# Causal attention of a fused block: scores of two units issued together in the two halves of the rows

### What is the reference?

```python
t = t + _L1_attn_ref(_ln_t(t), W_qkv, b_qkv, W_out, b_out)
...
qkv = inputs @ W_qkv + b_qkv
q, k, v = jnp.split(qkv, 3, axis=2)
attn = jnp.einsum('bhsd,bhtd->bhst', q, k) * scale
causal = jnp.tril(jnp.ones((S, S), dtype=bool))
attn = jnp.where(causal[None, None], attn, -jnp.inf)
attn = jax.nn.softmax(attn, axis=-1)
out = jnp.einsum('bhst,bhtd->bhsd', attn, v)
return out.transpose(0, 2, 1, 3).reshape(B, S, D) @ W_out + b_out
```

### Which lines change?

The units of an image pair run in the order image 0 heads 0, 1, 2, image 1 heads 2, 0, 1, so that each two neighbours have their operands in opposite halves of the rows. For that, `keys_out` puts head 2 of the second image into rows 64 to 127 of `cq2`, by four copies of 256 columns where there were two of 512. `scores` is called for every second unit and issues two units interleaved: first both multiplies of 128 columns, then both of 256, then one mask multiply for each unit that covers both diagonal blocks (256 columns). It waits until the exponentials of the unit two before have been taken, where it waited for the unit three before. The second score multiply no longer carries the start flag.

```diff
@@ -148,6 +148,7 @@
         (_, cqk, cq2, cv, _, cp, cpt, co) = views([
             (CAT,), (2, 2, N), (2, 2, N), (2 * NT, AH, AD + 1), (376,), (2, 3 * P), (2, 3 * P), (NT, D)])
         CU = 2 * AH
+        CORDER = (0, 0), (0, 1), (0, 2), (1, 2), (1, 0), (1, 1)
         CUNITS = PAIRS * CU
 
 
@@ -672,9 +673,9 @@
             def normal(w):
 
                 it, u = divmod(w, CU)
-                b, h = divmod(u, AH)
+                b, h = CORDER[u]
                 dve.wait_ge(c_o, w + 1)
-                if it and h == 0:
+                if it and u % AH == 0:
 
                     dve.wait_ge(o_tr, 2 * it + b - 1)
                 po = ps[:, 5, 0:2 * (AD + 1)].rearrange("p (t c) -> p t c", c=AD + 1)
@@ -914,10 +915,13 @@
                     A.activation(cqk[:, j % 2, 1, :], ps[:, bank, :], ACT.Identity, bias=bcol[:, CKB:CKB + 1])\
                         .then_inc(c_qt, 1)
                 else:
-                    A.activation(cq2[0:AD, j % 2, 0, :], ps[0:AD, bank, :], ACT.Identity, scale=AD ** -0.5,
-                                 bias=bcol[0:AD, CQB + 1:CQB + 2])
-                    A.activation(cq2[0:AD, j % 2, 1, :], ps[AD:P, bank, :], ACT.Identity, bias=bcol[AD:P, CKB + 1:CKB + 2])\
-                        .then_inc(c_qt, 1)
+                    for b in range(2):
+                        rows, cols = slice(AD * b, AD * b + AD), slice(T * b, T * b + T)
+                        A.activation(cq2[rows, j % 2, 0, 0:T], ps[0:AD, bank, cols], ACT.Identity, scale=AD ** -0.5,
+                                     bias=bcol[0:AD, CQB + 1:CQB + 2])
+                        last = A.activation(cq2[rows, j % 2, 1, 0:T], ps[AD:P, bank, cols], ACT.Identity,
+                                            bias=bcol[AD:P, CKB + 1:CKB + 2])
+                    last.then_inc(c_qt, 1)
 
             def exponentials(w):
 
@@ -1271,22 +1275,25 @@
             def scores(w):
 
                 it, u = divmod(w, CU)
-                b, h = divmod(u, AH)
-                if u in (0, 2):
+                if u < 4:
                     pe.wait_ge(c_qt, 3 * it + (2 if u == 0 else 3))
-                if w >= 3:
-                    pe.wait_ge(c_p, w - 2)
-                if h < 2:
-                    rows = slice(AD * h, AD * h + AD)
-                    q, k = cqk[rows, it % 2, 0, :], cqk[rows, it % 2, 1, :]
-                else:
-                    q, k = cq2[0:AD, it % 2, 0, :], cq2[0:AD, it % 2, 1, :]
-                t0 = b * T
-                bank = ps[:, w % 3, :]
-                mm(bank[:, 0:P], q[:, t0:t0 + P], k[:, t0:t0 + P], start=True, stop=False)
-                mm(bank[:, 0:P], identb[:], maskb[:], start=False, stop=True)
-                mm(bank[:, P:3 * P], q[:, t0 + P:t0 + T], k[:, t0:t0 + T], start=True, stop=False)
-                mm(bank[:, 2 * P:3 * P], identb[:], maskb[:], start=False, stop=True).then_inc(c_s, 1)
+                if w >= 2:
+                    pe.wait_ge(c_p, w - 1)
+                two = []
+                for n in range(2):
+                    b, h = CORDER[u + n]
+                    if h < 2:
+                        rows, t0, src = slice(AD * h, AD * h + AD), b * T, cqk
+                    else:
+                        rows, t0, src = slice(AD * b, AD * b + AD), 0, cq2
+                    two.append((src[rows, it % 2, 0, t0:t0 + T], src[rows, it % 2, 1, t0:t0 + T], ps[:, (w + n) % 3, 0:3 * P]))
+                for q, k, bank in two:
+                    mm(bank[:, 0:P], q[:, 0:P], k[:, 0:P], start=True, stop=False)
+                for q, k, bank in two:
+                    mm(bank[:, P:3 * P], q[:, P:T], k, start=False, stop=False)
+                for q, k, bank in two:
+                    mm(bank.rearrange("p (a b) -> p a b", b=P)[:, 0:3:2], identb[:],
+                       maskb[:].unsqueeze(1).broadcast_to([P, 2, P]), start=False, stop=True).then_inc(c_s, 1)
 
             def turning(w):
 
@@ -1349,13 +1356,12 @@
             image_values(0, 3)
             scores(0)
             image_values(1, 4)
-            scores(1)
 
             for w in range(CUNITS):
                 it, u = divmod(w, CU)
                 j, f = it + 1, 2 * PAIRS + it + 1
                 turn, more = u == (1 if it == 0 else 0), j < PAIRS
-                if w + 2 < CUNITS:
+                if w % 2 == 0 and w + 2 < CUNITS:
                     scores(w + 2)
                 if turn:
 
```

### What did one profiled run look like?

How to read it: one execution, slowest core, us unless ns; L and a number is a source line. 1 busy time by engine, 2 the same in 40 slices (tenths; PEclk the granted TensorE clock), 3 DMA queues, 4 the chain that set the end, 5 groups by cost and what they waited for, 6 DMA issues and landing times.

```text
span 956.9 us, 14902 instructions
## 1 busy us (share of the span) xinstructions
PE 872.8 (91%) x5408; PEld 700.7 (73%) x5408; DVE 473.1 (49%) x1013; ACT 459.7 (48%) x937; POOL 180.3 (19%) x257
## 2 busy tenths in 40 slices
PE   2789979888997979999999899998999999998998
PEld 1765766586586658887888659985899669985898
DVE  4887497687757773346555640045201640055001
ACT  5877368458646834325444542434424543433322
POOL 3050022004000012115610340004200340015000
PEclk9999799979987999999999999999999999999999
DMA  7000000001000000001100300000000000000000
GB/s 193 1 27 13 1 11 26 0 0 33 0 1 0 1 27 22 11 12 34 46 1 1 116 1 1 1 17 0 0 0 0 16 0 0 0 16 1 1 1 17
DMA packets 12711, 15.50 MB, mean 16 GB/s; under 512 B 5312, under 2 KB 10560, under 8 KB 12544
## 3 DMA queue, kind: packets, MB, share of 16 engines
q1 hardware_dynamic: 10656, 9.46, 3.2%
q0 software_dynamic: 2016, 5.51, 2.1%
HBM read 13.39 MB, written 1.57 MB: 16 GB/s over the span
## 4 chain that ended last, share of the span: by engine, by line
PE 73%; DVE 16%; issue 6%; ACT 3%; DMA 1%; SPq 0%; DVEq 0%; POOL 0%; ACTq 0%; POOLq 0%
PE ps L221 20%; PE ps L1503 13%; PE ps L1430 6%; PE ps L1518 4%; PE ps L1169 4%; DVE area L273 4%; PE ps L1250 4%; PE ps L1092 3%; PE ps L1072 3%; PE ps L1288 2%; DVE room L577 1%; ACT area L882 1%; PE ps L1052 1%; DVE dstat L742 1%; PE ps L1209 1%
## 5 line engine op out<-in xcount | busy, mean ns | idle before, releaser
L221 PE MATMUL ps<-xs,ws 128*128 128x512 f32 x460 | 128.6, 425 | 13.3 <-DVE xs L500 9.1
L1503 PE MATMUL ps<-area 128*128 128x192 f32 x768 | 127.4, 326 | 0.0
L1503 PEld LDWEIGHTS ps<-area 128*128 128x128 f32 x768 | 124.8, 190 | 2.0 <-issue 0.5
L221 PE MATMUL ps<-ws,wx 128*128 128x512 f32 x480 | 116.2, 397 | 1.3 <-DVE ws L763 1.3
L221 PEld LDWEIGHTS ps<-xs,ws 128*128 128x128 f32 x460 | 88.2, 200 | 32.7 <-issue 8.9
L1020 ACT ACTIVATE area<-ps,bcol 128x512 f32<-128x512 f32 x96 | 65.7, 689 | 86.6 <-PE ps L221 86.6
L221 PEld LDWEIGHTS ps<-ws,wx 128*128 128x128 f32 x480 | 89.2, 188 | 22.8 <-DVE ws L763 3.0
L774 DVE TENSOR_TENSOR area<-ps,area 128x384 f32<-128x384 f32 x32 | 17.9, 558 | 177.8 <-PE ps L1503 177.8
L882 ACT ACTIVATE area<-ps,nm 112x196 f32<-112x196 f32 (+1 forms) x240 | 85.8, 442 | 33.6 <-DVE nm L608 33.6
L412 POOL TENSOR_TENSOR area<-area,dstat 128x512 f32<-128x512 f32 x32 | 33.0, 1042 | 273.8 <-DVE dstat L739 273.8
L608 DVE TENSOR_REDUCE nm<-ps 112x4 f32<-112x784 f32 (+1 forms) x72 | 62.8, 876 | 37.1 <-PE ps L1072 28.0
(11 more groups left out here) (171 smaller groups left out, 1423.8 us busy)
## 6 DMA issues: line engine op xcount, KB each, us to landing
stage<-in_wall POOLq DMA_DIRECT2D x42, 128.0 KB, 2.4
area<-in_w2e SPq DMA_DIRECT2D x1, 2304.0 KB, 8.4
out<-xres SPq DMA_DIRECT2D x4, 384.0 KB, 2.6
xres<-in_x SPq DMA_DIRECT2D x1, 1152.0 KB, 7.3
area<-in_wall SPq DMA_DIRECT2D x2, 512.0 KB, 6.0
area<-in_w2a SPq DMA_DIRECT2D x1, 576.0 KB, 3.8
room<-in_rel SPq DMA_DIRECT2D x4, 128.0 KB, 5.4
xres<-in_x SPq DMA_DIRECT2D x1, 384.0 KB, 3.2
```

Of the source, the lines that this page charges most:

```text
L221: last = mm(out_, l, r, start=n == 0, stop=n == len(pairs) - 1)
L1503: last = mm(ps[:, 4 + b, s * D:s * D + D], hTd[:, m, b * T + s * P:b * T + s * P + P], w2x[:, e * MC + m, :], start=m == 0, stop=m == MC - 1)
```

### How long did it take before?

| What | Value |
|---|---|
| median of 3 runs | 961.5 us (959.38 to 962.42) |
| profiled execution, its own time | 958.58 us |
| its span | 956.9 us |
| granted TensorE clock, mean of the span | 0.97 |
| TensorE matmul busy | 872.8 us, 91% |
| VectorE busy | 473.1 us, 49% |
| ScalarE busy | 459.7 us, 48% |
| GpSimd busy | 180.3 us, 19% |
| chain that ended last, TensorE's share | 73% |

### What was predicted before the run?

TensorE was taken to set the stage's end: 1.56 us saved for each of 12 pairs, 18.7 us, less 1.5 us and 2.5 us given back, leaves about 15 us; 946.5 us forecast, range 941.5 to 954.0 us.

### Faster or slower?

Change in run time: -1.0%.

| | before | after |
|---|---|---|
| median of 6 runs each | 961.96 us (958.99 to 963.49) | 951.42 us (948.33 to 954.14) |
| ratio, 95% interval | | 0.9896 (0.9871 to 0.9921) |
| profiled execution, its span | 956.9 us | 949.7 us |
| stage of the causal attention, from its first score multiply to the first routing multiply | 434.04 to 530.19: 96.15 us | 436.17 to 521.18: 85.01 us |
| from there to the end of the span | 426.7 us | 428.5 us |

The kernel became faster by 10.5 us, 1.0%. The stage is 11.1 us shorter, and the part behind it 1.8 us longer. The start of the stage differs between executions for reasons ahead of it (434.04 us above, 438.4 us in a second profile of the kernel before), so the stage's own length is the better measure: that second profile gives 96.13 us.

What follows compares the result with a forecast made beforehand.

Steps and rivals of the forecast that it cites:

- 1.16 us forecast: Causal attention's scores on TensorE: a pair of units falls from 2.72 to 1.16 us, 18.7 us over 12 pairs.
- the group that it was scaled by: Windowed attention: four 196-column multiplies in alternating row halves take 0.85 us, four lone ones would take 2.1 us; ratio 0.40.
- the overlap that was named: Score multiplies of a pair, scaled by the windowed attention's alternating row halves: about 0.84 us instead of 2.08 us.
- The single pass for both masks: Masks of a pair: two multiplies instead of four, 0.32 us instead of 0.64 us.
- What was given back: Causal attention stage: 1.5 us at the first exponentials and 2.5 us at the last units taken off the saving.
- The wait of the second pair for the first exponentials: Start of the stage: the first pair's successor waits for the first exponentials; 1.5 us taken off.
- The last units: End of the stage: no projections to fill with, already 2.81 us idle in 15 us; 2.5 us taken off.
- The forecast's strongest way to the other side: Pairs' scores: halves do not overlap, every pair waits 1 us for exponentials; adds 8 us, 969.5 us; slower overall 0.04.

Runs made afterwards that it cites:

- the changed kernel with two reorderings: Changed kernel, first two units' maxima before first values copied out, previous unit's values multiplied before previous pair's output is turned; 949.44 us, ratio to kernel before 0.9869.

### Why was the prediction right, and where its sum was off?

The forecast was 946.5 us, a gain of 15 us; measured were 951.42 us against 961.96 us, a gain of 10.5 us, inside the range of 941.5 to 954.0 us.

**The scores got shorter by what was forecast.** TensorE is the engine that sets the stage's end. Two units held its chain for 2.72 us and hold it for 1.17 us now (1.16 us forecast): 12 x 1.55 us = 18.6 us. The estimate worked since the group that it was scaled by, in the windowed attention, has the same form: eight 64-row passes in a row, halves alternating. That the total agrees does not bear out the reason given for it: the group's 0.85 us is, by estimate, half of eight passes of 0.165 us (0.66 us) and one change from 128-row to 64-row multiplies (0.20 us), so the ratio taken from it held two causes.

**But half of that is not the overlap that was named.** The forecast put the whole fall of the score multiplies down to the two row halves working at once. With both units of a pair (the two that are issued together) put in the same half, so that nothing overlaps, the pair still fell to 1.84 us: 0.88 us of the 1.55 us come from the order, 0.67 us from the overlap. The order matters because each change between a 64-row and a 128-row multiply costs TensorE time: 0.20 us on the way in (two passes of 128 columns take 0.41 us, while their streaming takes 2 x 0.107 us) and 0.10 us on the way out (a mask behind a score multiply takes 0.16 us, a mask behind a mask 0.06 us). The old order (score, mask, score, mask) paid both twice in a unit, four times in a pair; the new one pays them once in a pair, 3 x 0.30 us = 0.9 us less. The weight loads have about these sizes (0.184 us for the 64-row float32 load, 0.097 us for the mask's), and behind a change the load starts together with its multiply (both at 471.11 us), while between multiplies of one height it starts 0.22 us ahead. Whether the load itself or the emptying of TensorE ahead of it takes the time, no run separates. The kernel before, with nothing but this order changed inside a unit, went from 1.36 to 1.05 us a unit and from 960.73 to 955.50 us, ratio 0.9939 (0.9919 to 0.9959).

The Trainium skill, page "TensorEngine Tiling (Array Packing)", section Tiling Modes, Key Properties, says that changing the tiling mode, not just the tile, drains TensorE. The trace agrees that a change costs time, 0.20 us and 0.10 us. The page "TensorE: Matmul & The Clock Gate" of the Trainium skill, section "The mechanism" of its Part 3, says that a weight load overlaps with multiplies under way only where the row group differs, though the same section also lets a load into the background weight buffer go ahead. Here the measurement differs from the first statement: with both units in one half, four passes of 256 columns took 0.87 us, their streaming alone (4 x 0.215 us), though each had a load of 0.188 us in the same rows.

**The single pass for both masks was worth next to nothing by itself.** Half of the masks' time was expected to go by halving their number. With four masks of 128 columns behind one another in place of two of 256 a pair took 0.34 us for them, not 0.32 us. The 0.3 us were won by gathering them; they are part of the 0.9 us above.

**What was given back was mis-sized: 4.0 us assumed, 9.3 us measured** (18.6 us saved, of which the profiles show 9.3 us won: 11.1 us in the stage less 1.8 us behind it). Its parts:

- New gaps in the stage, 5.1 us (3.36 to 8.48 us). The wait of the second pair for the first exponentials was foreseen at 1.5 us and is 2.10 us. Three gaps of 0.85 us were not foreseen: with scores in every second iteration only, the odd ones have nothing to cover VectorE's work on the next inputs. That these lie on the path is shown by the changed kernel with two reorderings that brought them to 0.78 and 0.35 us: its stage fell from 85.0 to 83.1 us.
- The last units were expected to leave 2.5 us more idle. They leave the same four gaps of about 0.7 us as before; that term was zero. It is luck that the 4.0 us assumed for gaps lie near the 5.1 us measured: this term, which did not come, stood in for the 2.55 us of the three gaps that were not foreseen.
- The clock, 3.1 us, was not in the sum at all. Granted at 2.4 GHz throughout the stage before, it fell to 1.2 GHz where the stage ends: 1.2 us in the last projection, 1.9 us in the first ten routing multiplies (4.49 us for 2.62 us). It held in both profiles of the kernel before and fell in that of the changed kernel and in those of all five variants with shorter scores. Over all executions the mean granted clock gives the same 3.1 us (39.4 us lost in the mean of six, 36.3 us in the mean of 26 before), with a scatter of some 3 us between single ones.
- The remaining 1.1 us (9.3 - 5.1 - 3.1) are not settled. About 0.8 us may belong to the gaps too, by estimate: ahead of a gap of 0.68 us the next multiply starts 1.06 us behind the last one, where it follows 0.22 us behind at full pace, so a gap costs 0.16 us more than its idle time, and five are new (2.10, 0.28 and three of 0.85 us).

The forecast's strongest way to the other side, halves that do not overlap and a wait of 1 us at every pair, did not occur: in the steady part no pair waits for exponentials.

**The main cause:** TensorE, the bottleneck of the stage, spends 1.17 us in place of 2.72 us on the scores of two units, a little over half of it by fewer changes between 64-row and 128-row multiplies, the rest by the overlap of the two row halves. About half of those 18.6 us came back, as gaps that the shorter scores uncovered and as a lower clock at the stage's end.

### What carries over to other kernels?

Before packing half-height multiplies into the two halves of the rows, put those of one height next to one another: the order alone was worth 0.30 us a unit here, without a new layout or schedule. When work is gathered into every second iteration, look at what the other iterations were covering, and move something there. And when a saving is taken from the rows of another stage, check that the group it is scaled by has the same neighbours, or two causes are taken for one.

### What was not expected of the hardware?

A float32 multiply with 64 rows has no fixed price: two passes of 256 columns took 0.63 us behind a 128-row multiply and 0.43 us behind a 64-row one. Two 64-row passes in opposite halves overlap completely: 0.43 us for four of 256 columns against 0.87 us in one half.

The clock fell to half at the stage's end in the profiles of all six kernels with shorter scores, and in none of two profiles of the kernel before, although the gaps right ahead of it (0.68, 0.68 and 0.74 us) are the same in both. The kernel before with the order inside a unit changed was busy on TensorE for 14.92 of the 15.00 us from 500 to 515 us, and its clock fell too, so idle time well ahead of the tail does not explain it. In two slower variants with the gap of 2.10 us, both units in one half and the units one after the other, the clock also fell behind that gap; in the changed kernel, with the same gap, it did not. What decides is open.
